# Masking the second block's scores on VectorE, refining the roots on POOL, and one copy for a step's values

## The edit

It does three things. In maxima and scores, block 1 is masked by VectorE as blocks 3 and 2 are, one head at a time: two masked maxima of 256 columns stand in for one reduction of 512, and TensorE's two mask matmuls in each of these tasks are gone. The three refinements of the roots of batches 0 to 5 and their offsets are made by POOL, in the steps g = 2 and g = 3 of the next batch (four operations a refinement in place of three, two for the offset in place of one), and POOL's normalisation of a later batch (first_norm) is in step g = 1 and no longer in g = 3. And load_v copies the values of a step in one operation and no longer in four.

```diff
@@ -138,6 +138,7 @@
 
 
 AHEAD_QKV = 2
+ON_POOL = BATCH - 2
 
 
 def layer(nc, x, wq, wk, wv, wo, bo, gate_w, w1, b1, w2, b2, out):
@@ -284,6 +285,7 @@
         wperm, consts, const_step = sem("wperm"), sem("consts"), sem("const_step")
         slots_set, rows_cleared, zeros_set = sem("slots_set"), sem("rows_cleared"), sem("zeros_set")
         ln = sem("ln")
+        pool_root, offset_step = sem("pool_root"), sem("offset_step")
         var_done, std_done, mean_done = sem("var_done"), sem("std_done"), sem("mean_done")
         xn_ready, xT_ready, xT_copied = sem("xn_ready"), sem("xT_ready"), sem("xT_copied")
         q_ready, q_first, q_rest, q_second, qsplit_done = (
@@ -574,6 +576,29 @@
                                               ALU.subtract, ALU.mult)
                 last.then_inc(xn_ready, 1)
 
+            def refine_roots(b, n):
+
+                y = guess2[:, :].bitcast(F32)
+                if n == 0:
+                    pool.wait_ge(guess_step, (b + 1) * 4)
+                at_least(pool, pool_root, (b * 3 + n) * 4)
+                pool.tensor_tensor(square2[:, :], y, y, ALU.mult).then_inc(pool_root, 1)
+                pool.wait_ge(pool_root, (b * 3 + n) * 4 + 1)
+                pool.tensor_tensor(near2[:, :], square2[:, :], half2[:, :], ALU.mult).then_inc(pool_root, 1)
+                pool.wait_ge(pool_root, (b * 3 + n) * 4 + 2)
+                pool.tensor_scalar(square2[:, :], near2[:, :], 1.5, None, ALU.add).then_inc(pool_root, 1)
+                pool.wait_ge(pool_root, (b * 3 + n) * 4 + 3)
+                dst = rstd2[:, b * CH:(b + 1) * CH] if n == 2 else y
+                pool.tensor_tensor(dst, square2[:, :], y, ALU.mult).then_inc(pool_root, 1)
+
+            def offset_roots(b):
+
+                tiles = slice(b * CH, (b + 1) * CH)
+                pool.wait_ge(pool_root, (b + 1) * 12)
+                pool.tensor_tensor(near2[:, :], mv[:, tiles, 0], rstd2[:, tiles], ALU.mult).then_inc(offset_step, 1)
+                pool.wait_ge(offset_step, b + 1)
+                pool.tensor_scalar(offset2[:, tiles], near2[:, :], -1.0, None, ALU.mult).then_inc(roots_ready, 1)
+
             def score_x(b):
 
 
@@ -592,10 +617,9 @@
 
             def load_v(b, g):
                 own_wait()
-                for c in range(CH):
-                    last = pool.tensor_copy(Vs[:, g, c, :, 0:HD],
-                                            v_all[:, b * CH + c, g * 32:(g + 1) * 32].rearrange("p (h d) -> p h d", d=HD))
-                last.then_inc(v_loaded, 1)
+                pool.tensor_copy(Vs[:, g, :, :, 0:HD],
+                                 v_all[:, b * CH:(b + 1) * CH, g * 32:(g + 1) * 32].rearrange("p c (h d) -> p c h d", d=HD))\
+                    .then_inc(v_loaded, 1)
 
             def mask(s, i):
 
@@ -690,8 +714,14 @@
                     add_bias(b + AHEAD_QKV)
                 if g == 3 and b + AHEAD_QKV < BATCH:
                     score_x(b + AHEAD_QKV)
-                if g == 3 and b + 1 + AHEAD_QKV < BATCH:
+                if g == 1 and b + 1 + AHEAD_QKV < BATCH:
                     first_norm(b + 1 + AHEAD_QKV)
+                if g == 2 and not first and not last:
+                    refine_roots(b - 1, 0)
+                    refine_roots(b - 1, 1)
+                if g == 3 and not first and not last:
+                    refine_roots(b - 1, 2)
+                    offset_roots(b - 1)
                 if last and g == 3:
                     scatter(b - 1, 0)
 
@@ -1018,7 +1048,7 @@
                     pe.wait_ge(qk_loaded[g], (b + 1) * QK_LOADS)
                 for j, h, c0 in SCORE_TASKS[a]:
                     n = (j + 1) * P
-                    alone = len(SCORE_TASKS[a]) == 1 and s >= PE_MASKED
+                    alone = j > 0 and s >= PE_MASKED
                     last = pe.matmul(psS[:, bank, c0:c0 + n], Qs[0:QK_ROWS, g, h, j * P:n], Ks[0:QK_ROWS, g, h, 0:n],
                                      start=True, stop=alone)
                     if not alone:
@@ -1368,9 +1398,12 @@
                 if heads > 1:
                     src = src.rearrange("p (h n) -> p h n", h=heads)
 
-                if heads == 1 and s >= PE_MASKED:
-                    dve.tensor_tensor_reduce(src, mask_row[:, (CH - 1 - j) * P:], src, 1.0, NEG, ALU.add, ALU.max,
-                                             maxs[:, par, j, h:h + 1]).then_inc(scores_used[bank], 1)
+                if j > 0 and s >= PE_MASKED:
+                    for _, head, c0 in SCORE_TASKS[a]:
+                        one = psS[:, bank, c0:c0 + (j + 1) * P]
+                        last = dve.tensor_tensor_reduce(one, mask_row[:, (CH - 1 - j) * P:], one, 1.0, NEG, ALU.add, ALU.max,
+                                                        maxs[:, par, j, head:head + 1])
+                    last.then_inc(scores_used[bank], 1)
                 else:
                     dve.tensor_reduce(maxs[:, par, j, h:h + heads], src, AX_X, ALU.max).then_inc(scores_used[bank], 1)
 
@@ -1413,6 +1446,7 @@
 
                 if part == 0:
                     dve.wait_ge(moments_done, b + 1)
+                    at_least(dve, roots_ready, b)
                     dve.tensor_scalar(var2[:, :], mv[:, b * CH:(b + 1) * CH, 1], EPS, None, ALU.add).then_inc(guess_step, 1)
                 if part == 1:
                     dve.wait_ge(guess_step, b * 4 + 1)
@@ -1430,20 +1464,20 @@
                 if part == 0:
                     if n == 0:
                         dve.wait_ge(guess_step, (b + 1) * 4)
-                    at_least(dve, root_step, (b * 3 + n) * 3)
+                    at_least(dve, root_step, ((b - ON_POOL) * 3 + n) * 3)
                     dve.tensor_tensor(square2[:, :], y, y, ALU.mult).then_inc(root_step, 1)
                 if part == 1:
-                    dve.wait_ge(root_step, (b * 3 + n) * 3 + 1)
+                    dve.wait_ge(root_step, ((b - ON_POOL) * 3 + n) * 3 + 1)
                     dve.tensor_tensor(near2[:, :], square2[:, :], half2[:, :], ALU.mult).then_inc(root_step, 1)
                 if part == 2:
-                    dve.wait_ge(root_step, (b * 3 + n) * 3 + 2)
+                    dve.wait_ge(root_step, ((b - ON_POOL) * 3 + n) * 3 + 2)
                     dst = rstd2[:, b * CH:(b + 1) * CH] if n == 2 else y
                     dve.scalar_tensor_tensor(dst, near2[:, :], 1.5, y, ALU.add, ALU.mult).then_inc(root_step, 1)
 
             def offset_roots(b):
 
                 tiles = slice(b * CH, (b + 1) * CH)
-                dve.wait_ge(root_step, (b + 1) * 9)
+                dve.wait_ge(root_step, (b - ON_POOL + 1) * 9)
                 dve.scalar_tensor_tensor(offset2[:, tiles], mv[:, tiles, 0], -1.0, rstd2[:, tiles], ALU.mult, ALU.mult)\
                     .then_inc(roots_ready, 1)
 
@@ -1716,24 +1750,16 @@
                             guess_roots(b - 1, a - 1)
                         if a in (4, 6, 7):
                             best_expert(b - 1, (4, 6, 7).index(a))
-                        if a >= 8:
-                            refine_roots(b - 1, 0, a - 8)
                         if a >= 9:
                             second_expert(b - 1, a - 9)
                     if g == 3 and not first and not last:
                         if a < 5:
                             second_expert(b - 1, a + 2)
-                        if 6 <= a < 9:
-                            refine_roots(b - 1, 1, a - 6)
                         if a == 9:
                             positions(b - 1, psO)
                     if g == 0 and b >= 2:
                         if a < 2:
                             place_rows(b - 2, a)
-                        if a in (3, 4, 6):
-                            refine_roots(b - 2, 2, (3, 4, 6).index(a))
-                        if a == 7:
-                            offset_roots(b - 2)
                     if (b, g) == (KNOWN + 1, 1) and a == 7:
                         keep_counts()
                     if b + AHEAD_QKV < BATCH:
```

## The program it belongs to

```python
x = x + attn(layernorm(x))        # (8, 512, 128), 16 heads, head size 8
x = x + ffn(layernorm(x))

def attn(x):
    q, k, v = x @ Wq, x @ Wk, x @ Wv          # split into heads
    s = einsum('bqhd,bkhd->bhqk', q * scale, k)
    s = where(causal, s, -inf)
    return einsum('bhqk,bkhd->bqhd', softmax(s), v) @ Wo + bo

def ffn(x):                                    # F = 512, E = 8, TOPK = 2
    probs = softmax(x @ gate_w.T)
    topk_probs, topk_idx = top_k(probs, 2)
    hidden = relu(x @ w1[e] + b1[e])
    return sum over the two: topk_prob * (hidden @ w2[e] + b2[e])
```

## Where the time went without the edit

| what | value |
|---|---|
| median of 3 runs | 501.37 us (500.82 to 501.64) |
| profiled execution, its own time | 502.77 us |
| its span | 501.0 us |
| mean granted TensorE clock | 0.977 of full |
| PE busy | 460.4 us (92%) |
| PEld (weight loads) busy | 327.1 us (65%) |
| DVE (VectorE) busy | 405.5 us (81%) |
| ACT (ScalarE) busy | 360.5 us (72%) |
| POOL busy | 304.8 us (61%) |
| 60 to 310 us: PE, DVE, ACT, POOL busy | 240.5, 218.1, 188.1, 169.3 of 250 us |
| behind 345 us (experts): PE, DVE, ACT, POOL busy | 140.6, 109.3, 105.1, 86.5 of 156 us |

### One profiled run, no edit

One profiled execution on the slowest core, in us unless ns is written; L12 is line 12 of the kernel. 1 busy time (PEld: TensorE's weight loads), 2 busy tenths in 40 slices (PEclk: granted clock), 3 DMA queues, 4 the chain that ended last, 5 costly groups with the idle time before them and its releaser, 6 DMA issues.

```text
span 501.0 us, 14328 instructions
## 1 busy us (share of the span) xinstructions
PE 460.4 (92%) x4121; PEld 327.1 (65%) x4121; DVE 405.5 (81%) x1487; ACT 360.5 (72%) x782; POOL 304.8 (61%) x603
## 2 busy tenths in 40 slices
PE   3798999999999999999999999998999999999990
PEld 1545566566455555655655655645999899999990
DVE  6988788998988898898889899887777775557886
ACT  8575777778777767786777776787678667777760
POOL 5615538447577677866866766582577775545551
PEclk9868999999999999999999999999999999999997
DMA  8324232232233323324333422672233432225655
GB/s 235 122 89 123 86 100 84 87 100 85 79 105 89 104 87 120 104 70 122 100 89 102 126 85 80 178 220 74 68 85 88 103 100 76 68 77 172 192 157 154
DMA packets 49453, 54.92 MB, mean 110 GB/s; under 512 B 6563, under 2 KB 41553, under 8 KB 49376
## 3 DMA queue, kind: packets, MB, share of 16 engines
q1 hardware_dynamic: 44736, 45.18, 31.6%
q0 software_dynamic: 4320, 8.47, 5.1%
q10 hardware_dynamic: 320, 0.36, 0.3%
HBM read 34.96 MB, written 17.90 MB: 106 GB/s over the span
## 4 chain that ended last, share of the span: by engine, by line
PE 60%; DVE 22%; POOL 6%; issue 5%; ACT 4%; DMA 2%; ACTq 0%; POOLq 0%; DVEq 0%; SPq 0%
PE psO L1059 12%; PE psT L1221 10%; PE psS L1022 8%; DVE psS L1372 7%; PE psM L1232 7%; DVE maxs L1375 6%; PE psO L1232 6%; PE psT L1035 5%; PE psS L1221 3%; PE psS L1211 2%; PE psM L1069 1%; POOL PT L608 1%; ACT PT L835 1%; PE psS L1025 1%; POOL sorted_x L639 1%
## 5 line engine op out<-in xcount | busy, mean ns | idle before, releaser
L835 ACT ACTIVATE PT<-psT 128x512 f32<-128x512 f32 x320 | 172.5, 597 | 70.9 <-PE psO L1059 45.8
L1372 DVE CUSTOM_DVE_ANT_0 psS<-mask_row,psS 128x512 f32<-128x512 bf16 (+1 forms) x232 | 142.6, 624 | 33.4 <-PE psS L1022 33.1
L1022 PE MATMUL psS<-Ks,Qs 96*128 96x128 bf16 (+3 forms) x512 | 133.8, 309 | 8.5 <-DVE maxs L1375 6.6
L1035 PE MATMUL psT<-Qs,Ks 108*128 108x384 bf16 (+3 forms) x512 | 109.6, 300 | 2.9 <-ACT PT L835 2.1
L608 POOL TENSOR_SCALAR_AFFINE_SELECT PT<-PT 128x512 f32<-128x512 f32 x124 | 76.6, 634 | 52.9 <-ACT PT L835 52.3
L719 POOL DMA_INDIRECT token_y<-Qs,y_row x71 | 70.3, 990 | 54.0 <-DVE Qs L1768 43.0
L1022 PEld LDWEIGHTS psS<-Ks,Qs 96*128 96x128 bf16 x512 | 50.8, 100 | 50.9 <-DVE maxs L1375 24.7
L639 POOL DMA_INDIRECT sorted_x<-xn,place x64 | 64.2, 1003 | 29.0 <-issue 10.3
L1375 DVE TENSOR_REDUCE maxs<-psS 128x2 f32<-128x512 f32 (+3 forms) x120 | 76.1, 669 | 4.6 <-PE psS L1025 3.7
L1059 PE MATMUL psO<-PT,Vs 128*32 128x512 f32 (+3 forms) x1024 | 75.9, 436 | 0.0
L1035 PEld LDWEIGHTS psT<-Qs,Ks 108*128 108x128 bf16 x512 | 44.1, 97 | 30.4 <-ACT PT L835 11.0
(11 more groups left out here) (260 smaller groups left out, 734.0 us busy)
## 6 DMA issues: line engine op xcount, KB each, us to landing
Qs<-q_parts SPq DMA_DIRECT2D x96, 96.0 KB
Ks<-k_parts SPq DMA_DIRECT2D x95, 96.0 KB
xs_t<-sorted_x SPq DMA_DIRECT2D x71, 65.0 KB
w_sb<-in_L_ffn_w SPq DMA_DIRECT2D x16, 256.0 KB
k_parts<-kparts SPq DMA_DIRECT2D x8, 384.0 KB, 2.9
q_parts<-qparts SPq DMA_DIRECT2D x8, 384.0 KB, 3.5
x_all<-in_L_attn_x SPq DMA_DIRECT2D x8, 256.0 KB, 4.4
v_all<-token_y SPq DMA_DIRECT2D x4, 512.0 KB, 4.4
```

The lines of the kernel that those rows point to most:

```text
L835: act.activation(PT[:, n * T:(n + 1) * T], psT[:, bank, :], ACT.Exp).then_inc(prob_done[bank], 1)
L1022: last = pe.matmul(psS[:, bank, c0:c0 + n], Qs[0:QK_ROWS, g, h, j * P:n], Ks[0:QK_ROWS, g, h, 0:n], start=True, stop=alone)
L1035: last = pe.matmul(psT[:, bank, c0:c0 + T - i * P], Ks[0:ST_ROWS, g, h, i * P:(i + 1) * P], Qs[0:ST_ROWS, g, h, i * P:T], start=True, stop ...
L1372: dve.tensor_tensor_reduce(src, mask_row[:, (CH - 1 - j) * P:], src, 1.0, NEG, ALU.add, ALU.max, maxs[:, par, j, h:h + 1]).then_inc(scores ...
```

## Forecast, written ahead of the run

VectorE was taken to set the pace of the scores in the steady attention steps. The terms 12.8 - 4.2 - 2 + 1 = +7.6 us, less 3 us for steps ended by TensorE or POOL, gave 506.0 us, range 499.5 to 511.5.

## Measured

Change in run time: +0.98%.

The changed kernel took 506.93 us (median of 5 runs, 505.73 to 508.3) for 501.64 us before: ratio 1.0098, 95% interval 1.0079 to 1.0116. It is slower by 1%, 5.3 us.

A forecast was written before the change was run, and what follows sets the result against it.

The forecast's parts named there:

- VectorE sets the pace, and TensorE's saving counts for nothing: Steady attention steps: VectorE paces the scores; removing four mask matmuls a step, at most 0.17 us each, counts for nothing.
- a lump of 3 us: Attention steps in which TensorE or POOL ends last: 3 us taken off the predicted loss.
- A pair of masked maxima costs 0.22 us more than the reduction, 12.8 us in all: Block 1's maxima on VectorE: a pair costs 0.22 us more, a step 0.44, the 29 masked steps 12.8 us.
- The roots give VectorE 4.2 us back: Nine refinements and the offset leave VectorE in each of six batches: 0.7 us of its path each, 4.2 us gained.
- POOL's copy and first_norm's new place gain 1 us in all: On POOL, one value copy for four gains perhaps 2 us; first_norm meeting the bias addition gives 1 us back.
- The rival, 498 us by hidden small operations and TensorE's saving: Small operations hide behind masked maxima and TensorE's four matmuls are on most steps' path: near 498 us; chance of faster 0.22.

## Afterwards

### Why the direction and the size came out as forecast, and three of the steps did not

The forecast was 506.0 us and the measured time 506.93 us, and the place of the loss, VectorE's masked maxima, was named. But the sum reached it by errors that cancelled, so that the size came out is in good part luck.

**The main cause.** Moving block 1's masks to VectorE is enough for the whole loss: that move alone made the kernel slower by 1.0% (507.14 us for 501.88, ratio 1.0098), the same ratio as the full change. VectorE then takes two masked maxima of 256 columns, 0.73 us a pair from start to start, for one reduction of 0.60 us, and TensorE can't make the next scores before the maxima have freed their bank: its weight loads' waits for VectorE's maxima rose by that move from 21.2 to 31.0 us between 60 and 310 us (31.9 in the full change). What TensorE was spared is worth nothing that can be told in the time: with its four mask matmuls a step gone, block 1's mask left out of the maxima and VectorE as before the time was 501.4 us for 501.88 (ratio 0.9994, interval 0.9979 to 1.0009).

**The second cause, which overlaps with the first.** POOL's three parts were to pay for the masks and lose by themselves: alone they took 505.21 us for 501.88 (ratio 1.0073). So taking only the masks out of the full change gives back little: either part is enough for most of the loss. The losses do not add up, 1.0098 and 1.0073 give 1.0098 together, and the steps' lengths show why: they are limited in turn by VectorE and by POOL. The masks alone left the two steps of a batch around POOL's late stretch as they were (20.27 to 20.33 us) and lengthened the other two, by 0.68 us in batches 2 and 4 (19.62 to 20.30) and by 0.20 in 3 and 5. On top of POOL's parts, which make POOL late in those other two, they cost nothing there (20.85 to 20.87 us in batch 3).

**VectorE sets the pace, and TensorE's saving counts for nothing.** This step held, by the 0.9994 above (by its interval the saving is 1 us at most). It held only for part of the steps, though: after POOL's normalisation of a later batch (first_norm) POOL sets the pace. The forecast took off a lump of 3 us for steps in which TensorE or POOL ends last, and no row gave its size.

**A pair of masked maxima costs 0.22 us more than the reduction, 12.8 us in all.** This term was mis-sized. From start to start the pair costs 0.13 us more, 0.27 a step, 7.8 us over 29 steps. The forecast took durations (0.42 for 256 columns, 0.85 for the pair) beside a start-to-start time of the reduction (0.60). Their difference is 0.25 us, and the step to 0.22 was not worked out: small operations were said to hide in part. A masked maximum of 256 columns is 0.45 us long but lets the next one start after 0.37. Of the 7.8 us some 3.9 showed in the profiled attention steps (294.42 to 298.35 us), while the timed medians differ by 5.3 us. The rest stays open: behind the last of these steps, where neither kernel was changed, the two profiled executions differ by 1.7 us (154.7 and 156.4), and such differences stand between others of the kernels tried too.

**The roots give VectorE 4.2 us back.** This step failed: it gave VectorE's path 0.7 us a batch, for which no row was read, and put POOL's added work at nothing. With the roots alone on POOL the kernel took 507.2 us for 502.69 (ratio 1.0089). Six small operations of POOL, 1.64 us by its timeline, stand behind first_norm and ahead of the values' copy, the masks of PT and the split of the maxima in a stretch in which POOL was already the last to finish, and two steps grew from 20.27 to 22.00 us, in three of the batches by 5.0 us together. The two steps with six of VectorE's ten operations gone came to 19.48 to 19.70 us in batches 3 to 5, for 19.62. With block 1's masks on VectorE, first_norm back in g = 3 and the single copy kept its relief did show, 20.30 or 19.82 to 19.64 us in two steps, and the two others grew by 1.31 us.

**POOL's copy and first_norm's new place gain 1 us in all.** This step failed too; no row gave the sizes. The copy did shrink, from 4 x 208 ns to 289. But first_norm moved to the step of the bias addition cost 0.6% by itself (505.06 us for 502.69, ratio 1.006): the two steps that it left got 0.58 us shorter, 20.27 to 19.69, and the two that it went to 1.89 us longer, 19.62 to 21.51. In the full change it is nonetheless no worse than the old place, which took 507.77 us (ratio 1.0129, interval 1.0103 to 1.0155, overlapping 1.0079 to 1.0116), since the roots' operations would stand behind it there. What the single copy is worth alone was not tried. An estimate from two traces: with the roots on POOL and first_norm in its old place, the two steps around POOL's late stretch took 22.00 us with four copies (0.65 us) and 21.64 with one (0.29), where block 1's masks, which also differ, changed nothing by themselves; that is 0.36 us in each of two batches and 0.19 in a third, some 0.9 us for the 2 that were forecast.

**The rival, 498 us by hidden small operations and TensorE's saving.** It is out: TensorE's saving was measured as nothing, and VectorE's small operations did not hide the pairs.

### What to carry to other kernels

Ask of each step, not of the average, which engine ends last. POOL was busy 61% of the span before, the least of the four engines that compute, and yet 1.64 us of small work put on it came out in full in three batches, because it stood between a long operation and what TensorE waited for; 2.2 us of the same kind a step earlier, where POOL still had waits behind it, did not. When work moves between engines, price both sides from start to start, and look for the place in the receiving engine's order from which the next consumer is not fed.

### What the runs showed of the hardware that was not expected

POOL's small operations cost nearly as much as far larger ones: each of 128x4 elements took about 0.2 us, and about 0.3 from start to start where each waits for the one before (with the roots alone on POOL four of them started at 201.40, 201.67, 201.97 and 202.28 us), where a copy of 128x128 took 0.29.

A small VectorE operation on SBUF was held up beside POOL's work. In the changed kernel the second-expert operation with two SBUF inputs took 1.1 us in three batches, against at most 0.22 before. POOL's and VectorE's timelines of the changed kernel at 148 us:

```profile
148.25 1.83 POOL L632 TENSOR_SCALAR_AFFINE_SELECT PT<-PT 128x512 f32<-128x512 f32 x3
```

```profile
148.49 1.10 DVE L1529 TENSOR_TENSOR rt<-rest,lg 128x32 f32<-128x32 f32 x1
149.51 0.68 DVE L1404 CUSTOM_DVE_ANT_0 psS<-mask_row,psS 128x512 f32<-128x512 bf16 x1
```

The three masks are 0.6 us each, so the operation, which began 0.24 us into the first, ended about 0.1 us behind the second. With POOL's three parts alone it took 1.23 us and again ended about 0.1 us behind the second mask (begun at 146.09, the masks at 145.98). The Trainium skill, "SBUF — State Buffer", section "Who interferes with whom", has VectorE and GpSimd share a pair of ports as an exclusive lock, and a VectorE operation with two SBUF inputs contend with a GpSimd operation that reads SBUF. This trace agrees in that the operation was held, but the wait lasted over two masks and not one. No run isolates the ports as the cause. With first_norm alone in g = 1 the operation took 0.54 us beside another kind of POOL's work: it ran from 186.78 to 187.32, and POOL's indirect store of sorted rows from 186.30 to 187.28. With first_norm back in g = 3 and all else of the change kept, the same operation took at most 0.21 us: it depends on what POOL does at just this time. With block 1's masks alone moved to VectorE it took at most 0.22 us, and that kernel lost the full 1.0%, so this contention is not the main cause of the loss.
